# Per-engine orders of work and another making of the value matrices in a four-layer cross-attention kernel

### Which function is being tuned?

```python
def wide_layer(x, ctx, mask_A, mask_B, Wq, Wk, Wv, Wo, bo, idx_A, idx_B):   # layers 0, 2, 3
    q, k, v = x @ Wq, ctx @ Wk, ctx @ Wv          # x (4,512,128), ctx (4,77,256), 16 heads of 64
    q, k, v = (a.reshape(4, -1, 16, 64).transpose(0, 2, 1, 3) for a in (q, k, v))
    logits = einsum('bhqd,bhkd->bhqk', q, k) * 64 ** -0.5
    col_bias = zeros((512, 77))
    col_bias = col_bias.at[:, idx_A].set((-20.0 * (1 - mask_A))[:, None])
    col_bias = col_bias.at[:, idx_B].set((-20.0 * (1 - mask_B))[:, None])
    probs = softmax(logits + col_bias[None, None], axis=-1)
    out = einsum('bhqk,bhkd->bhqd', probs, v).transpose(0, 2, 1, 3).reshape(4, 512, 1024)
    return out @ Wo + bo + x

def normed_layer(x, ctx, wq, wk, wv, wo, norm_w):                            # layer 1
    xn = x * rsqrt(mean(x * x, -1) + 1e-5) * norm_w
    # 16 query heads of 8, 4 key/value heads, 77 keys; softmax; out @ wo
    return x + attention(xn @ wq, ctx @ wk, ctx @ wv) @ wo
```

### Which lines change?

The one list is replaced by four lists, one for each engine, each written out step by step; they contain the same kinds of steps in other places. PSUM banks go round in TensorE's list, and a tile's two turning steps (8 chunks, 2 chunks) are now steps of their own. SPLIT_BY_VECTOR stays, and VectorE's list names its splits of weights.

In the wide layers the steps w and the turns of vw go. The heads are paired as (h, h + 8). In a chunk there are now 64 keys of one head and 64 keys of its neighbour. vw is made directly with keys in its rows: each product has 64 rows of v and 64 columns of keys, lies on a quarter of TensorE's 128 x 128 array and moves 128 columns of Wo; four batches take 16 such products each. The other 13 keys of each head are made as before, model columns in rows (others, 16 products of 52 columns), and turned in 8 blocks (turned). GpSimd multiplies a tile in two instructions: the 208 other columns into a buffer of their own, rest, with three places, and the 1024 in place. ScalarE copies the last two chunks in one instruction.

```diff
-CHUNKS = [(c * P, min(P, HK - c * P)) for c in range((HK + P - 1) // P)]
+
+
+HALF = 64
+OTHER = KEYS - HALF
+CHUNKS = [(2 * KEYS * i + OTHER, 2 * HALF) for i in range(8)] + [(8 * OTHER * i, 8 * OTHER) for i in range(2)]
 NCHUNK = len(CHUNKS)
-LAST_ROWS = CHUNKS[-1][1]
+
+
+def half_keys(z):
+    return slice(OTHER, KEYS) if z == 0 else slice(0, HALF)
+
+
+def other_keys(z):
+    return slice(0, OTHER) if z == 0 else slice(HALF, KEYS)
...
+REST_RING = 3
...
-for at_tile in range(-3, LAYERS * TILES + 1):
-    SCHEDULE = SCHEDULE + step_of(at_tile)
...
+TENSOR_ORDER = """
+ctx0.0 marks0.0 k0.0 k0.1 m0.0 k0.2 m0.1 k0.3 m0.2 m0.3 m0.4 m0.5 m0.6 m0.7 v0.0 scores0.0 v0.1 v0.2 scores0.1 v0.3
+others0.0 scores0.2 vw0.0 turned0.0 scores0.3 turn0.0 vw0.1 turn0.1 scores0.4 turn0.2 vw0.2 turn0.3 scores0.5 turn0.4
+turn0.5 turn0.6 turn0.7 scores0.6 out0.0 out0.1 ctx1.0 turn0.8 scores0.7 out0.2 out0.3 out0.4 turn0.9 scores0.8
...
+scores1.10 turn1.13 newx0.3 turn1.14 sums1.3 scores1.11 turn1.15 turn1.16 turn1.17 o1.3 vw1.3 scores1.12 k2.0 k2.1
+scores1.13 k2.2 k2.3 o1.4 turn1.18 turn1.19 o1.5 turn1.20 proj1.1 scores1.14 turn1.21 turn1.22 m2.0 m2.1 scores1.15
+turn1.23 turn1.24 m2.2 o1.6 o1.7 m2.3 m2.4 o1.8 m2.5 m2.6 m2.7 v2.0 scores2.0 turn1.25 turn1.26 v2.1 turn1.27
+scores2.1 v2.2 v2.3 scores2.2 turn1.28 turn1.29 turn1.30 proj1.2 scores2.3 turn1.31 turn2.0 turn2.1 o1.9 o1.10
+scores2.4 vw2.0 vw2.1 scores2.5 turn2.2 turn2.3 o1.11 turn2.4 proj1.3 scores2.6 turn2.5 turn2.6 vw2.2 turn2.7
+scores2.7 out2.0 out2.1 out2.2 turn2.8 turn2.9 scores2.8 others2.0 vw2.3 turned2.0 scores2.9 turn2.10 turn2.11 out2.3
...
+final3.2 out3.28 out3.29 out3.30 final3.3 out3.31 final3.4 final3.5 final3.6 final3.7
+"""
...
-            def w_(l, c):
-                bank = take("w", l, c)
-                if c % 4 == 0:
-                    at = PIECE_AT[l, "wo", c // 4]
+            def wait_wo(l):
+                for i in range(2):
+                    at = PIECE_AT[l, "wo", i]
                     pe.wait_ge(s_load[at % WRING], 16 * (at // WRING + 1))
-                pe.wait_ge(s_act, BY_ACT["v", l, c // 2, 0])
-                for i in range(2):
-                    rows = slice(HDIM * i, HDIM * i + HDIM)
-                    nc.tensor.matmul(ps[:, bank + i, 0:BK], by_pair(w_sb, l, "wo", c)[rows], vT[rows, c],
-                                     start=True, stop=True).then_inc(s_full, 1)
+
+            def others_(l, _):
+
+                bank = take("others", l, 0)
+                wait_wo(l)
+                pe.wait_ge(s_act, BY_ACT["v", l, 3, 0])
+                for c in range(PAIRS):
+                    for y in range(2):
+                        rows = slice(HDIM * y, HDIM * y + HDIM)
+                        values = vT[rows, c].rearrange("p (b k) -> p b k", k=KEYS)[:, :, other_keys(c % 2)]
+                        mm = nc.tensor.matmul(ps[:, bank + y, c * BATCH * OTHER:(c + 1) * BATCH * OTHER],
+                                              by_pair(w_sb, l, "wo", c)[rows], values, start=True, stop=True)
+                        if c == PAIRS - 1:
+                            mm.then_inc(s_full, 1)
+
+            def turn_others(l, _):
+                bank = take("turned", l, 0)
+                pe.wait_ge(s_act, BY_ACT["others", l, 0, 0])
+                for i in range(2 * BATCH):
+                    rows = others[:, place(l, i // 2), i % 2 * 8:i % 2 * 8 + 8].rearrange("p h k -> p (h k)")
+                    mm = nc.tensor.transpose(ps[0:8 * OTHER, bank + i // 4, i % 4 * P:(i % 4 + 1) * P], rows, ident_sb)
+                    if i % 4 == 3:
+                        mm.then_inc(s_full, 1)
...
-            def turn_vw(l, b):
+            def vw_(l, b):
+
                 if l == NORMED:
                     return turn_group_values(l, b)
                 bank = take("vw", l, b)
-                pe.wait_ge(s_act, BY_ACT["w", l, PAIRS - 1, 0])
-                if b < BATCH:
-                    flat = vwT[:, place(l, b)].rearrange("p h k -> p (h k)")
-                    for c in range(8):
-                        mm = nc.tensor.transpose(ps[:, bank + c // 4, c % 4 * P:(c % 4 + 1) * P],
-                                                 flat[:, c * P:(c + 1) * P], ident_sb)
-                        if c % 4 == 3:
-                            mm.then_inc(s_full, 1)
-                else:
-                    for i in range(2 * BATCH):
-                        at, rows = CHUNKS[8 + i % 2]
-                        flat = vwT[:, place(l, i // 2)].rearrange("p h k -> p (h k)")
-                        mm = nc.tensor.transpose(ps[0:rows, bank + i // 4, i % 4 * P:(i % 4 + 1) * P],
-                                                 flat[:, at:at + rows], ident_sb)
-                        if i % 4 == 3:
-                            mm.then_inc(s_full, 1)
+                wait_wo(l)
+                pe.wait_ge(s_act, BY_ACT["v", l, 3, 0])
+                for g in range(4):
+                    for z in range(2):
+                        for y in range(2):
+                            rows, c = slice(HDIM * y, HDIM * y + HDIM), 2 * g + z
+                            values = vT[rows, c].rearrange("p (b k) -> p b k", k=KEYS)[:, place(l, b), half_keys(z)]
+                            mm = nc.tensor.matmul(ps[HALF * z:HALF * z + HALF, bank + y, g * C:(g + 1) * C],
+                                                  values, by_pair(w_sb, l, "wo", c)[rows], start=True, stop=True)
+                            if g == 3 and z == 1:
+                                mm.then_inc(s_full, 1)
...
-            def turn(l, t):
-                pe.wait_ge(s_prob, l * TILES + t + 1)
-                bank = take("turn", l, t, 0)
-                for c, (at, rows) in enumerate(chunks(l)[0:8]):
-                    mm = nc.tensor.transpose(ps[:, bank + c // 4, c % 4 * P:(c % 4 + 1) * P],
-                                             prob[:, t % RING, at:at + rows], ident_sb)
-                    if c % 4 == 3:
+            def turn(l, n):
+
+                t, end = divmod(n, 2)
+                if not end:
+                    pe.wait_ge(s_prob, l * TILES + t + 1)
+                bank = take("turn", l, n)
+                source = rest[:, (l * TILES + t) % REST_RING] if end and l != NORMED else prob[:, t % RING]
+                for c, (at, rows) in enumerate(chunks(l)[8:] if end else chunks(l)[0:8]):
+                    mm = nc.tensor.transpose(ps[0:rows, bank + c // 4, c % 4 * P:(c % 4 + 1) * P],
+                                             source[:, at:at + rows], ident_sb)
+                    if c % 4 == 3 or c == 1 and end:
                         mm.then_inc(s_full, 1)
...
-            def w_(l, c):
-                bank = slot_banks("w", l, c)
-                act.wait_ge(s_full, FULL["w", l, c, 0])
-                nc.scalar.copy(two_heads(vwT, c), ps[:, bank:bank + 2, 0:BK].rearrange("p h (b k) -> p h b k", k=KEYS)
-                               ).then_inc(s_act, 1)
+            def keep_others(l, _):
+                bank = slot_banks("others", l, 0)
+                act.wait_ge(s_full, FULL["others", l, 0, 0])
+                for y in range(2):
+                    of_half = ps[:, bank + y, 0:PAIRS * BATCH * OTHER].rearrange("p (c b k) -> p c b k", b=BATCH, k=OTHER)
+                    last = nc.scalar.copy(others[:, :, 8 * y:8 * y + 8].rearrange("p b c k -> p c b k"), of_half)
+                last.then_inc(s_act, 1)
+
+            def keep_turned(l, _):
+                bank = slot_banks("turned", l, 0)
+                act.wait_ge(s_full, FULL["turned", l, 0, 0])
+                by_chunk = ps[0:8 * OTHER, bank:bank + 2].rearrange("p a n -> p (a n)").rearrange("p (b c n) -> p b c n", c=2, n=C)
+                nc.scalar.copy(vw[0:8 * OTHER, :, 8:10], by_chunk).then_inc(s_act, 1)
...
-            def keep_pT(l, t):
+                    return
+                nc.scalar.copy(vw[:, b, 0:8].rearrange("p c n -> p (c n)"),
+                               ps[:, bank:bank + 2].rearrange("p a n -> p (a n)")).then_inc(s_act, 1)
+
+            def keep_pT(l, n):
+                t, end = divmod(n, 2)
                 b, j = t // TPB, t % TPB
                 to = pT[:, b % 2, :, j * P:(j + 1) * P]
-                bank = slot_banks("turn", l, t, 0)
-                for i in range(2):
-                    act.wait_ge(s_full, FULL["turn", l, t, 0] - 1 + i)
-                    last = nc.scalar.copy(to[:, 4 * i:4 * i + 4], ps[:, bank + i].rearrange("p (c n) -> p c n", n=P))
-                last.then_inc(s_act, 1)
-                bank = slot_banks("turn", l, t, 1)
-                act.wait_ge(s_full, FULL["turn", l, t, 1])
-                if l == NORMED:
-                    both = ps[0:2 * REST, bank, 0:2 * P].rearrange("p (c n) -> p c n", n=P)
-                    nc.scalar.copy(to[0:2 * REST, 8:10], both).then_inc(s_act, 1)
+                bank = slot_banks("turn", l, n)
+                if not end:
+                    for i in range(2):
```

(120 more changed lines are left out.)

117 lines of the change are left out of this document (73 added, 44 removed).

### Where does the old version spend its time?

One profiled execution on the slowest core, in us unless ns is written; L12 is line 12 of the kernel. 1 busy time (PEld: TensorE's weight loads), 2 busy tenths in 40 slices (PEclk: granted clock), 3 DMA queues, 4 the chain that ended last, 5 costly groups with the idle time before them and its releaser, 6 DMA issues.

```text
span 456.9 us, 6176 instructions
## 1 busy us (share of the span) xinstructions
PE 420.0 (92%) x2408; PEld 306.0 (67%) x2408; DVE 344.5 (75%) x395; ACT 265.1 (58%) x473; POOL 209.8 (46%) x127
## 2 busy tenths in 40 slices
PE   8888799999999999777988989999999999997986
PEld 4776587766656566444756667867786668886874
DVE  5569788989797858987757787899966776977821
ACT  3676576555566665784565865576646666443620
POOL 2373433773567643563513745365613425332420
PEclk9999899999999999998998999999999999998999
DMA  8231000100000001001100000200100000000001
GB/s 259 73 102 59 24 1 0 24 0 0 25 0 1 1 24 48 23 23 47 47 25 22 23 2 0 70 24 24 46 1 0 1 0 1 1 13 11 14 23 34
DMA packets 8660, 12.79 MB, mean 28 GB/s; under 512 B 926, under 2 KB 3435, under 8 KB 8632
## 3 DMA queue, kind: packets, MB, share of 16 engines
q1 hardware_dynamic: 8456, 12.02, 8.9%
q10 hardware_dynamic: 176, 0.39, 0.3%
HBM read 11.35 MB, written 1.05 MB: 27 GB/s over the span
## 4 chain that ended last, share of the span: by engine, by line
PE 76%; DVE 15%; ACT 5%; issue 1%; DMA 1%; POOL 1%; SPq 0%; DVEq 0%; POOLq 0%
PE ps L596 19%; PE ps L647 19%; PE ps L603 10%; PE ps L484 9%; DVE prob L897 6%; DVE mx L890 5%; PE ps L575 4%; PE ps L522 2%; PE ps L609 2%; PE ps L625 2%; PE ps L541 2%; ACT pT L737 2%; PE ps L510 2%; DVE tot L904 1%; DMA w_sb<-in_w 1%
## 5 line engine op out<-in xcount | busy, mean ns | idle before, releaser
L997 POOL TENSOR_TENSOR prob<-prob,rec 128x1232 f32<-128x1232 f32 x64 | 144.1, 2252 | 151.0 <-DVE rec L906 151.0
L647 PE MATMUL ps<-pT,vw 128*128 128x512 f32 (+3 forms) x320 | 117.9, 490 | 1.9 <-DVE xT L916 1.9
L737 ACT COPY pT<-ps 128x512 f32<-128x512 f32 x128 | 68.9, 589 | 72.1 <-PE ps L603 71.8
L890 DVE TENSOR_REDUCE mx<-ps 128x16 f32<-128x1232 f32 x64 | 91.9, 1436 | 9.7 <-PE ps L575 8.0
L897 DVE TENSOR_TENSOR prob<-ps,mx 128x1232 f32<-128x1232 f32 x64 | 92.3, 1442 | 6.7 <-PE ps L484 0.5
L904 DVE TENSOR_REDUCE tot<-prob 128x16 f32<-128x1232 f32 x64 | 91.2, 1426 | 0.0
L596 PE MATMUL ps<-m_hi,xT_hi 128*128 128x512 f32 x144 | 61.9, 430 | 12.4 <-DVE prob L897 10.4
L756 ACT ACTIVATE prob<-prob 128x1232 f32<-128x1232 f32 x48 | 59.4, 1237 | 21.4 <-DVE prob L897 21.0
L603 PE MATMUL ps<-vectors_sb,prob 128*128 128x128 f32 x512 | 69.0, 279 | 0.0
L941 POOL TENSOR_TENSOR w_lo<-w_sb,w_hi 128x512 fp32r<-128x512 f32 (+1 forms) x30 | 37.8, 1261 | 65.8 <-ACT w_hi L681 65.8
L647 PEld LDWEIGHTS ps<-pT,vw 128*128 128x128 f32 (+1 forms) x320 | 54.8, 190 | 19.2 <-issue 16.1
(11 more groups left out here) (111 smaller groups left out, 534.6 us busy)
## 6 DMA issues: line engine op xcount, KB each, us to landing
w_sb<-in_w SPq DMA_DIRECT2D x36, 256.0 KB, 2.6
xT<-in_x SPq DMA_DIRECT2D x4, 256.0 KB, 5.5
out_x<-out_sb SPq DMA_DIRECT2D x8, 128.0 KB, 1.8
ctx_sb<-in_ctx ACTq DMA_DIRECT2D x1, 308.0 KB
w_sb<-in_w SPq DMA_DIRECT2D x2, 128.0 KB, 2.1
vectors_sb<-in_vectors SPq DMA_DIRECT2D x1, 205.5 KB, 4.4
pT<-in_ranks ACTq DMA_DIRECT2D x1, 70.1 KB
idx_sb<-in_idx SPq DMA_DIRECT2D x1, 4.8 KB
```

The source lines that it names most:

```text
L647: mm = nc.tensor.matmul(ps[:, OUT_BANK, 0:tiles * P], vw[0:rows, b, c], pT[0:rows, b % 2, c, j * P:(j + tiles) * P], start=(c == 0), stop= ...
L737: last = nc.scalar.copy(to[:, 4 * i:4 * i + 4], ps[:, bank + i].rearrange("p (c n) -> p c n", n=P))
L890: nc.vector.tensor_reduce(mx[:, t % RING], by_heads, AX.X, ALU.max).then_inc(s_max, 1)
L997: nc.gpsimd.tensor_tensor(by_head(prob[:, t % RING]), by_head(prob[:, t % RING]), rec[:, t % RING].unsqueeze(2).to_broadcast([P, HEADS, KE ...
```

### How long did it take before?

| What | Before |
|---|---|
| time, median of 3 runs | 460.92 us (459.89 to 461.26) |
| profiled execution: its time, its span | 458.66 us, 456.9 us |
| granted TensorE clock, mean of the span | 0.985 of full speed |
| TensorE matmul busy | 420.0 us (92%) |
| VectorE busy | 344.5 us (75%) |
| ScalarE busy | 265.1 us (58%) |
| GpSimd busy | 209.8 us (46%) |
| ScalarE copies of step w (L714) | 24, mean 678 ns, 15.3 us |
| ScalarE copies of a tile's last two chunks (L745, L746) | 48 and 48, mean 283 and 277 ns |
| GpSimd's multiplication of a tile (L997) | 64, mean 2252 ns, 144.1 us |
| chain that ended last | TensorE 76%, VectorE 15%, ScalarE 5% |

### What did the forecast say?

The prediction took TensorE to bound the kernel nearly everywhere, with VectorE's subtraction also holding up the normed layer and its edges. From 460.9 us it took 4 and then 3 us for the waits: about 454 us, range 445 to 463.

### Faster or slower?

Change in run time: -7.1%.

The changed kernel takes 428.72 us (median of 4 runs, 425.86 to 429.63); the kernel before took 461.03 us beside it. The ratio is 0.9293, 95% interval 0.9245 to 0.9341: 7.1% faster, some 32 us. The forecast was 454 us, with 445 us as its lower bound.

What follows compares the result with a forecast made beforehand.

Steps and rivals of the forecast that it cites:

- The price of the new vw: Making vw directly in the wide layers: 7.5 us for a layer against 9.3, three layers saving some 5 us.
- The feared case: Quarter products don't overlap: 13.6 us for a layer, 15.6 with the others, total 480 us; slower was given 0.21.
- GpSimd's second instruction: GpSimd's multiplication of a tile: perhaps 0.3 us more latency, hidden behind a period of six us.
- The remark that a part, in layer 2, would turn into waits: Layer 2's share of the some 5 us saved may partly become waits; TensorE is busy only 33.3 of 40 us.
- The orders: The new step orders move layer 2's preparation in the normed layer; some 3 us of waits expected back.
- the 15.7 us of waits: TensorE's waits for VectorE's subtraction in the normed layer and at its edges, 10.4 and 5.3 us.

### Why was the prediction right and wrong?

The direction was right, the size was not: 454 us was forecast, 428.72 us measured (before 461.03), below the range of 445 to 463.

**The price of the new vw: right.** The forecast took 7.5 us for a layer against 9.3, 5.5 for the quarter products and 2 for the rest; the trace has 6.9, 4.2 and 2.7. That the sum came out so near is in part two errors that offset each other. The feared case, quarter products that don't overlap, 13.6 us for a layer's 64, did not come: four of them share 0.26 us, 4.2 us for the 64. GpSimd's second instruction adds 0.21 us to a tile (552 and 1910 ns for 2252), 0.3 was forecast, and it is almost hidden: TensorE waited 1.3 us in all for these multiplications. With the old common order kept and only the new vw taken, the kernel ran 3 us faster (ratio 0.9937); the forecast had put 4. The remark that a part, in layer 2, would turn into waits also held: TensorE's idle time rose by 1.8 us there, and by 2.7 us in layer 0, of which the forecast did not speak.

**The orders: the step that failed.** The forecast said "of the 15.7 us of waits I expect some 3 us back". Between the kernel with one common list as before and the changed one with four lists, both with the new vw, lie 28 us of time (456.95 to 428.72), 25.6 us of span (452.9 to 427.3). So this term was mis-sized eight- to ninefold, and the new orders are the main cause of the measured outcome: 28 of its 32 us, given the new vw. The orders were taken as a shuffle of a part of TensorE's waits, and three things in the trace were left unread:

- VectorE's own waits. In the old orders it stood 9.2 us at the four residual additions of layer 1, whose products TensorE makes only behind the next scores and the turns. With only these four steps one place later in VectorE's list, the kernel with the old orders and the new vw fell from 457 to 446 us, 11 us. The changed kernel takes the same waits away by making these products ahead of the scores; 0.5 us of them is left. The opposite test: giving the changed kernel another VectorE list, in which 84 of its 195 steps stand one or two places and five steps three to ten places from where they were, made it 504.6 us, 76 us slower, with all other lists untouched.
- Where TensorE's work lay. In layer 1 it was 92.4 us before and 92.3 after, but before it was 98% busy in the first half and 82% in the second, after it 100% and 96%; the layer takes 8.6 us less. This is not apart from the first point: with the old places of TensorE's steps and only the four additions moved, layer 1 took 98.6 us, with the old lists 102.9, with the new ones 94.2. A kernel with TensorE's new list, in which the other engines follow one common list that puts a residual addition behind the subtraction and the sums of its interval, needed 93.3 us for this layer; it took 447.7 us in all, no less than the 446 us of the four moves. What TensorE's places are worth over the whole kernel by themselves is not shown.
- TensorE's other idle time. It was 36.9 us, not only the 15.7 us booked on the subtraction, and 17.0 us of it went away. Idle time also costs more than itself. In three stretches of that 447.7 us kernel TensorE was idle 18.5 us for 4.7 in the changed one, and its mean granted clock there was 0.89 to 0.93 for 0.97 to 1.00; together this is 19.8 us, as much as lies between the two kernels.

These gains overlap: they aren't a sum. Lists of their own for ScalarE, VectorE and GpSimd are worth 19 us against this one common list, from 447.7 to 428.7, and at most that against the best common list, which was not looked for: in its costliest stretch TensorE waits 4.2 us for a residual addition that this list puts too late. How much belongs to which engine was not taken apart, beyond the finding that ScalarE's placing of its exponentials gives nothing (428.97 us with them put back). Nor does any run separate the order of the PSUM banks, which goes with TensorE's list, from the places of its steps.

**The two halves give more together.** The new vw gave 3 us on the old orders and 18 us on the new ones (447.07 us with the old vw there). The second number is an upper bound, since the old steps had to be placed by hand in the new lists, and 9.6 us of it arise in the first four tiles of layer 2, where TensorE ran at a clock of 0.94 and waited. The likely reading, only argued, is that work taken from TensorE becomes time only where VectorE is not waited for, and the new orders have removed most such places.

### What carries over to other kernels?

In a pipeline of in-order engines, read the wait list of every engine, not just of the busiest: a cheap step (here an addition of 0.7 us) that stands ahead of the step on which the loop turns, and waits for something made late, stops the loop. There are two cures, and each was worth measuring: take the cheap step later, or make what it waits for earlier. Later is not always better: taken too late, such a step cost TensorE 4.2 us at one place. Before pricing removed work, compare an engine's busy share in adjacent stretches; in layer 1 some 7.6 us of work went from a full stretch to one with holes, and the layer became 8.6 us shorter. And when lists are rewritten, test one engine's list at a time: mostly a step or two of difference in one of them cost 76 us, while the arithmetic that the change saved gave 3 us by itself.

### What did the runs show of the hardware?

Products on quarters of the array do run side by side: four of 64 x 64 with 128 columns share 0.26 us. One product of 512 columns on the whole array took 0.96 us before (359.41 to 360.37 us), so one of 128 would take 0.24 us by its columns. Narrow products gained little from being narrow: two of 52 columns, on two halves of the rows, shared 0.24 us (16 in 1.92 us), while by the 0.61 us that two of 308 columns shared before the columns would need 0.10 us. What sets their distance no run takes apart.

TensorE's granted clock follows its holes. The same number of TensorE instructions (2696) was busy 407.4 us in the changed kernel, which was idle 19.9 us and had a mean clock of 0.991 of the full 2.4 GHz, and 431.7 us in the one with the other VectorE list, which was idle 73.0 us and had 0.934. So 24 of the 77 us of span between them are not waits but the same instructions at a lower clock. TensorE's busy time and clock in tenths over the span of the second, in 40 slices:

```profile
PE   8998898897999996689678899669878699998965
...
PEclk9998999799999997989989999799997799998979
```

Five of the six slices with a clock of 0.7 stand in or next to a slice in which TensorE was busy for six tenths. The first of them does not, and some slices with six tenths have 0.9: a slice is 12.6 us long, too coarse to say more.
